# Feed-forward activations of an attention + ternary feed-forward layer on eight cores: transposes moved from TensorE to DMA transfers, and the first tile's quantizing moved ahead of the last block's normalizing

## What was changed

The transposes, pf_t and ScalarE's copies go. The sync engine issues a DMA transpose of f_xq into f_xT for each tile (turn_x), and four DMA transposes of quarters of f_gq into f_gT (turn_g; the last tile's go into the space of the gate weights). TensorE waits on the transfers' semaphores. On VectorE, the first tile's quantizing moves ahead of the last block's normalizing. On the sync engine, the loads of the second half of the up weights and of x rows 2 and 3 move from ahead of the last block's rc_d transfer to behind it.

```diff
     pf_g = [psum(ff, f"pf_g{i}") for i in range(2)]
     pf_u = [psum(ff, f"pf_u{i}") for i in range(2)]
-    pf_t = [psum(ff, f"pf_t{i}", BF16, 1024) for i in range(2)]
+    pf_x = [psum(ff, f"pf_x{i}") for i in range(2)]
     pf_d = [psum(ff, f"pf_d{i}") for i in range(2)]
     ff.close()
+    f_gT2 = f_wg.bitcast(BF16)[:, 0:2].rearrange("q b c n -> q (b c n)")
+    def g_rows(j):
+        return f_gT2 if j == NTT - 1 else f_gT
     def x_row(i):
...
         sy.wait_ge(t_h, 64)
         turn_h(1)
+        def turn_x(i):
+            sy.wait_ge(f_xqd, i + 1)
+            if i >= 2:
+                sy.wait_ge(f_u, (i - 1) * NIB)
+            sy.dma_start_transpose(out=f_xT[:, i % 2, :].rearrange("q (c n) -> q c n", n=128),
+                                   in_=f_xq[:]).then_inc(d_xt, 16)
+        def turn_g(j):
+            if j == NTT - 1:
+                sy.wait_ge(f_g, NTT * NIB)
+            elif j:
+                sy.wait_ge(f_dn, 2 * j)
+            for c in range(4):
+                o = slice(c * 1024, (c + 1) * 1024)
+                sy.wait_ge(f_gqd, 4 * j + c + 1)
+                sy.dma_start_transpose(out=g_rows(j)[:, o].rearrange("q (c n) -> q c n", n=128),
+                                       in_=f_gq[:, o]).then_inc(d_gt[c], 16)
         for n in range(NBK):
             if n == 28:
...
                 sy.dma_start(out=t16[:, 4 * g:4 * g + 4],
                              in_=sums[32 * g:32 * g + 1, :]).then_inc(d_t, 16)
-            if n == NBK - 1:
-                sy.wait_ge(t_s, 2 * NIT)
-                for ib in range(4, NIB):
-                    sy.dma_start(out=f_wu[:, ib], in_=wuq_h[:, ib]).then_inc(d_wu[ib], 16)
-                sy.wait_ge(t_av, NBT)
-                for i in range(2, 4):
-                    sy.dma_start(out=x_row(i),
-                                 in_=x_full[i * 128:(i + 1) * 128, :]).then_inc(d_x[i], 16)
             sy.wait_ge(v_rc, n + 1)
             if n:
...
             if n + 2 < NCH + 2:
                 load_raw(n + 2)
+        for ib in range(4, NIB):
+            sy.dma_start(out=f_wu[:, ib], in_=wuq_h[:, ib]).then_inc(d_wu[ib], 16)
+        for i in range(2, 4):
+            sy.dma_start(out=x_row(i),
+                         in_=x_full[i * 128:(i + 1) * 128, :]).then_inc(d_x[i], 16)
+        turn_x(0)
         sy.wait_ge(g_ah, NBK)
         sy.wait_ge(d_ah, 16 * NBK)
         for k in range(4):
             sy.dma_start(out=f_wd[:, 8 * k:8 * (k + 1)],
                          in_=wdq_h[:, 8 * k:8 * (k + 1)]).then_inc(d_wd[k], 16)
-        for i in range(2, NTT):
-            if i >= 4:
-                sy.wait_ge(d_y[i % 4], 16 * (i // 4))
-                sy.dma_start(out=x_row(i),
-                             in_=x_full[i * 128:(i + 1) * 128, :]).then_inc(d_x[i % 4], 16)
-            sy.wait_ge(f_op, 2 * (i - 1))
-            sy.dma_start(out=atl[:, i % 2], in_=at_d[i]).then_inc(d_atl[i % 2], 16)
+        for i in range(NTT):
+            if i >= 1:
+                turn_g(i - 1)
+            if i + 2 < NTT:
+                sy.wait_ge(f_op, 2 * (i + 1))
+                sy.dma_start(out=atl[:, i % 2], in_=at_d[i + 2]).then_inc(d_atl[i % 2], 16)
+            if i + 1 < NTT:
+                turn_x(i + 1)
+            if 4 <= i + 2 < NTT:
+                sy.wait_ge(d_y[(i + 2) % 4], 16 * ((i + 2) // 4))
+                sy.dma_start(out=x_row(i + 2),
+                             in_=x_full[(i + 2) * 128:(i + 3) * 128, :]
+                             ).then_inc(d_x[(i + 2) % 4], 16)
+        turn_g(NTT - 1)
...
                 mm.then_inc(f_op, 1)
-        def x_transpose(i):
-            k = TR_NO["x", i]
-            te.wait_ge(f_xqd, i + 1)
-            if k >= 2:
-                te.wait_ge(f_te, k - 1)
-            else:
-                te.wait_ge(v_sm, NBK)
-                te.wait_ge(v_at, NBK)
-            for c in range(8):
-                mm = te.transpose(pf_t[k % 2][:, c * 128:(c + 1) * 128],
-                                  f_xq[:, c * 128:(c + 1) * 128], idb[:])
-            mm.then_inc(f_tr, 1)
         out_proj(0)
         for i in range(NTT + 1):
             if i + 1 < NTT:
                 out_proj(i + 1)
-            if i == 0:
-                x_transpose(0)
             if i < NTT:
-                te.wait_ge(f_te, TR_NO["x", i] + 1)
+                te.wait_ge(d_xt, 16 * (i + 1))
                 for ib in range(NIB):
                     n = i * NIB + ib
...
                                        f_wu[:, ib, c], start=(c == 0), stop=(c == 7))
                     mm.then_inc(f_u, 1)
-            if i + 1 < NTT:
-                x_transpose(i + 1)
             if i >= 1:
                 j = i - 1
-                for c in range(4):
-                    k = TR_NO["g", j, c]
-                    te.wait_ge(f_gqd, 4 * j + c + 1)
-                    te.wait_ge(f_te, k - 1)
-                    for ic in range(8):
-                        o = c * 1024 + ic * 128
-                        mm = te.transpose(pf_t[k % 2][:, ic * 128:(ic + 1) * 128],
-                                          f_gq[:, o:o + 128], idb[:])
-                    mm.then_inc(f_tr, 1)
                 for eh in range(2):
                     te.wait_ge(f_x1, 2 * min(j + 2, NTT - 1) + eh + 1)
                     if j:
                         te.wait_ge(f_y, 2 * (j - 1) + eh + 1)
                     for ic in range(32):
                         if eh == 0 and ic % 8 == 0:
-                            te.wait_ge(f_te, TR_NO["g", j, ic // 8] + 1)
+                            te.wait_ge(d_gt[ic // 8], 16 * (j + 1))
                             if j == 0:
                                 te.wait_ge(d_wd[ic // 8], 16)
-                        mm = te.matmul(pf_d[eh][:], f_gT[:, ic * 128:(ic + 1) * 128],
+                        mm = te.matmul(pf_d[eh][:], g_rows(j)[:, ic * 128:(ic + 1) * 128],
                                        f_wd[:, ic, eh * 512:(eh + 1) * 512],
                                        start=(ic == 0), stop=(ic == 31))
...
                           scale=1.0).then_inc(f_std, 1)
-        def x_evac(i):
-            k = TR_NO["x", i]
-            ac.wait_ge(f_tr, k + 1)
-            if i >= 2:
-                ac.wait_ge(f_u, (i - 1) * NIB)
-            ac.copy(f_xT[:, i % 2, :], pf_t[k % 2][:]).then_inc(f_te, 1)
         std(0)
-        x_evac(0)
-        for i in range(NTT + 1):
-            if i < NTT:
-                for ib in range(NIB):
-                    n = i * NIB + ib
-                    ac.wait_ge(f_g, n + 1)
-                    if n >= 2:
-                        ac.wait_ge(f_gud, n - 1)
-                    ac.activation(f_sg[:, n % 2, :], pf_g[n % 2][:], AFT.Silu,
-                                  scale=f_sc[:, i % 2, 0:1]).then_inc(f_si, 1)
-                    if ib == 1 and i + 1 < NTT:
-                        std(i + 1)
-            if i + 1 < NTT:
-                x_evac(i + 1)
-            if i >= 1:
-                j = i - 1
-                for c in range(4):
-                    k = TR_NO["g", j, c]
-                    ac.wait_ge(f_tr, k + 1)
-                    if j:
-                        ac.wait_ge(f_dn, 2 * j)
-                    ac.copy(f_gT[:, c * 1024:(c + 1) * 1024], pf_t[k % 2][:]).then_inc(f_te, 1)
+        for i in range(NTT):
+            for ib in range(NIB):
+                n = i * NIB + ib
+                ac.wait_ge(f_g, n + 1)
+                if n >= 2:
+                    ac.wait_ge(f_gud, n - 1)
+                ac.activation(f_sg[:, n % 2, :], pf_g[n % 2][:], AFT.Silu,
+                              scale=f_sc[:, i % 2, 0:1]).then_inc(f_si, 1)
+                if ib == 1 and i + 1 < NTT:
+                    std(i + 1)
...
             v.drain()
             if i:
-                v.wait_ge(f_tr, TR_NO["x", i - 1] + 1)
+                v.wait_ge(d_xt, 16 * i)
             v.tensor_scalar(f_xq[:], f_d[:], -M23, None, ALU.add).then_inc(f_xqd, 1)
...
         x_one(0)
         stats(0)
+        quant_rows(0)
         normed(NBK - 1)
-        quant_rows(0)
         for i in range(NTT):
             if i >= 2:
...
                 v.drain()
                 if i:
-                    v.wait_ge(f_tr, TR_NO["g", i - 1, c] + 1)
+                    v.wait_ge(d_gt[c], 16 * i)
                 v.tensor_scalar(f_gq[:, c * 1024:(c + 1) * 1024], gc, -M23, None,
                                 ALU.add).then_inc(f_gqd, 1)
...
```

More of the change, by code:

```diff
@@ L56, in tile_after @@
     return r if r < NT else None
[L60 to L66, removed]
 def build_program():
@@ L239, in build_program @@
     f_var = sem("f_var"); f_std = sem("f_std"); f_xqd = sem("f_xqd")
-    f_tr = sem("f_tr"); f_te = sem("f_te")
+    d_xt = sem("d_xt"); d_gt = [sem(f"d_gt{i}") for i in range(4)]
     f_g = sem("f_g"); f_si = sem("f_si"); f_u = sem("f_u"); f_gud = sem("f_gud")
```

## The computation

```python
x  = L0_attn_x                                   # (4, 4096, 1024) f32
h  = einsum('bse,end->bsnd', layernorm(x), proj) # 16 heads of 64
q  = einsum('bsnd,ndh->bsnh', h, attn_weight)
w  = softmax(einsum('bsnh,brnh->bsnr', q, h) / 64)
v  = einsum('brnd,ndh->brnh', h, value_weight)
x  = x + einsum('bsnr,brnh->bsnh', w, v).reshape(b, s, -1) @ out_w.T + out_b
# feed-forward: weights to {-1,0,1} * scale, rows of the activations to 8-bit integers * scale
z  = layernorm(x)
g  = silu(bitlinear(z, w_gate)) * bitlinear(z, w_up)     # inner size 4096
x  = x + bitlinear(g, w_down)
```

## The kernel as it stood

| what | value |
|---|---|
| time, median of 3 | 3098.64 us |
| time of the profiled execution / its span | 3100.24 us / 3098.7 us (slowest core) |
| TensorE busy | 2997.2 us (97%) |
| VectorE, ScalarE, GpSimd busy | 2036.2 us (66%), 1861.3 us (60%), 279.8 us (9%) |
| granted TensorE clock, mean of a core | 0.992 to 0.998 |
| feed-forward matmuls in the chain, share of the span | pf_g 7%, pf_u 7%, pf_d (down) 7%, pf_d (output projection) 5% |
| copy of f_gT out of pf_t by ScalarE | 1013 ns for 128x1024; 1% of the chain |
| quantizing a quarter of the gate product on VectorE | 749 + 694 ns for 128x1024 |

### One profiled run, no edit

How to read it: one execution, slowest core, us unless ns; L and a number is a source line. 1 busy time by engine, 2 the same in 40 slices (tenths; PEclk the granted TensorE clock), 3 DMA queues, 4 the chain that set the end, 5 groups by cost and what they waited for, 6 DMA issues and landing times.

```text
span 3098.7 us, 77547 instructions; the slowest of 8 cores (3090.1 to 3098.7 us)
## 1 busy us (share of the span) xinstructions
PE 2997.2 (97%) x29229; PEld 1277.0 (41%) x29229; DVE 2036.2 (66%) x2421; ACT 1861.3 (60%) x2762; POOL 279.8 (9%) x249
## 2 busy tenths in 40 slices
PE   4999999999999999999999999999999999999998
PEld 2444433333333333333333333333444444444444
DVE  5556458778778778777777897788555354344452
ACT  3466558888888888888888767766222122122221
POOL 3000000000000000000000250001000000000000
PEclk8999999999999999999999999999999999999999
DMA  4577841242142141241332300111300100100000
GB/s 143 168 267 266 253 109 50 77 104 61 58 105 76 50 128 46 64 117 50 88 86 68 112 9 16 63 44 42 116 21 21 41 21 21 41 21 28 35 8 21
DMA packets 141609, 241.41 MB, mean 78 GB/s; under 512 B 100800, under 2 KB 100928, under 8 KB 135872
## 3 DMA queue, kind: packets, MB, share of 16 engines
q1 hardware_dynamic: 129088, 194.50, 21.4%
q0 software_dynamic: 12160, 41.95, 3.9%
HBM read 177.31 MB, written 42.07 MB: 71 GB/s over the span
## 4 chain that ended last, share of the span: by engine, by line
PE 90%; DVE 4%; ACT 2%; issue 2%; DMA 1%; SPq 0%; DVEq 0%; ACTq 0%; POOL 0%; POOLq 0%
PE ps L569 22%; PE av L582 22%; PE ph L547 11%; PE pf_g L668 7%; PE pf_d L701 7%; PE pf_u L676 7%; PE psm L606 7%; PE pf_d L635 5%; DVE wlo L951 3%; ACT f_gT L822 1%; ACT w L765 1%; PE pm L510 1%; DMA msks<-msk 1%; PE pth L485 0%; PE ptl L488 0%
## 5 line engine op out<-in xcount | busy, mean ns | idle before, releaser
L951 DVE TENSOR_TENSOR wlo<-w 128x1024 bf16<-128x1024 f32 x1024 | 1266.9, 1275 | 368.3 <-ACT w L765 364.6
L765 ACT ACTIVATE w<-ps,cb 128x512 f32<-128x512 f32 x2048 | 1242.6, 694 | 324.2 <-PE ps L569 314.6
L569 PE MATMUL ps<-qq,hb 64*128 64x512 bf16 x6144 | 755.6, 379 | 2.1 <-ACT w L765 1.5
L582 PE MATMUL av<-w,vv 128*32 128x512 bf16 x8192 | 563.8, 393 | 2.0 <-issue 2.0
L569 PEld LDWEIGHTS ps<-qq,hb 64*128 64x128 bf16 x6144 | 258.1, 94 | 471.1 <-issue 239.8
L809 ACT ACTIVATE f_sg<-pf_g,f_sc 128x512 f32<-128x512 f32 x128 | 87.9, 687 | 599.1 <-PE pf_g L668 599.0
L582 PE MATMUL av<-wlo,vv 128*32 128x512 bf16 x4096 | 323.3, 378 | 14.2 <-DVE wlo L951 10.5
L606 PE MATMUL psm<-w,onesb 128*32 128x512 bf16 x2048 | 329.1, 394 | 0.3 <-DVE sums L956 0.2
L582 PEld LDWEIGHTS av<-w,vv 128*32 128x32 bf16 x8192 | 173.5, 95 | 343.5 <-issue 221.0
L606 PE MATMUL psm<-wlo,onesb 128*32 128x512 bf16 x2048 | 307.7, 379 | 0.0
L668 PE MATMUL pf_g<-f_wg,f_xT 128*128 128x512 fp8e4 x1024 | 243.6, 381 | 1.4 <-ACT f_xT L798 1.4
(11 more groups left out here) (129 smaller groups left out, 2328.5 us busy)
## 6 DMA issues: line engine op xcount, KB each, us to landing
raw<-wgT SPq DMA_DIRECT2D x16, 2048.0 KB, 11.2
raw<-wuT SPq DMA_DIRECT2D x16, 2048.0 KB, 10.7
raw<-wdT SPq DMA_DIRECT2D x16, 2048.0 KB, 11.3
xa<-x_full SPq DMA_DIRECT2D x32, 512.0 KB, 11.9
h_d<-hst POOLq DMA_DIRECT2D x48, 256.0 KB, 8.6
hb<-h_d SPq DMA_DIRECT2D x6, 2048.0 KB, 10.6
rbc<-rc_d SPq DMA_DIRECT2D x64, 128.0 KB, 4.3
at_d<-ahl POOLq DMA_DIRECT2D x32, 256.0 KB, 2.9
```

What stands on the lines that cost most here:

```text
L569: mm = te.matmul(ps[2 * (it % 2) + hx][:], h[64 * hx:64 * hx + 64, hl, rc * 128:(rc + 1) * 128], q[64 * hx:64 * hx + 64, ql, sc * 512:(sc ...
L582: te.matmul(av[n % 2][32 * g:32 * g + 32, :], v[:, vl, rc, 32 * g:32 * g + 32], w[g // 2], start=(first and rc == 0), stop=(last and rc == ...
L765: ac.activation(w32[:, it % 4, 512 * hx:512 * (hx + 1)], ps[2 * (it % 2) + hx][:], AFT.Exp, bias=cb[:, p % 2, 2 * sc + hx:2 * sc + hx + 1] ...
L951: v.tensor_tensor(wlo[:, k, :], w32[:, k, :], w16[:, k, 1::2], ALU.subtract).then_inc(v_wl, 1)
```

## On the chip

Change in run time: -2.3%.

| | before | after |
|---|---|---|
| time, median | 3098.58 us | 3029.24 us |
| ratio after / before, 95% interval | | 0.9772, 0.9758 to 0.9786 |
| profiled execution's time / span of its slowest core | 3100.24 / 3098.7 us | 3028.97 / 3026.8 us |
| last copy of softmax sums to first gate matmul, mean of 8 cores | 27.1 us | 24.0 us |
| first gate matmul to the end of the span, mean of 8 cores | 885.5 us | 815.4 us |

The change made the kernel 69 us, 2.3%, faster. By the last two rows of the table, the feed-forward became 70.1 us shorter and the passage from attention to it 3.1 us; the attention stage ended at the same time in both (the last copy of the sums began at 2181.3 us before and 2181.7 us after, means of eight cores). These are means over the cores of one execution each; the slowest cores of the two executions differ by 71.9 us, the medians of the runs by 69.3 us.

A forecast was written before the change was run, and what follows sets the result against it. The prediction took TensorE to bound the feed-forward, its chain leaving the matmuls only for transposes: 3098.6 - 67 + 1 gives 3033 us, 2.1% faster, range 3023 to 3049 us.

The forecast's parts named there:

- The main cause: Feed-forward, between up and down matmuls: the change removes a gap of 4.27 us per tile in a period of 56.12 us.
- The sum of the gaps: Feed-forward: 14 gaps of 4.27 us, two of about 3.4 us, about 0.5 us behind tile 0; 67 us saved.
- The transfers have time: Sync engine's queue, feed-forward: a tile's DMA transposes have 38 us after a down projection before they are wanted, enough.
- The feared case: DMA queue: a quarter costs 5 us or more, transposes queue behind loads; about 3115 us; no separate chance given.
- The passage: Attention to feed-forward: quantizing stops waiting for rc_d (9.09 us), loads precede the first x transpose; gate start unchanged, within 4 us.
- the 1 us that its sum adds: Whole-kernel sum: 1 us added back after subtracting the 67 us saved, not assigned to any place by the prediction.

## Afterwards

### Why the prediction was right

The forecast was 3033 us, 2.1% faster; measured were 3029.24 us, 2.3% faster, ratio 0.9772 (0.9758 to 0.9786).

**The main cause.** Between the up and the down matmuls of each tile TensorE stood for 4.27 us on forty transposes and on ScalarE's copies of them, and this gap is gone: the period of a tile fell from 56.12 to 51.80 us, and the feed-forward, from the first gate matmul to the end, from 885.5 to 815.4 us in the mean of eight cores. Two runs show that this gap is the gain. With the gate product's transposes and copies alone put back on TensorE and ScalarE, 52.7 us of the 70.1 us came back. With the forty transposes put back as idle work that feeds nothing, 35.9 us came back. So about half of the gap was transposing, 2.23 us per tile; the other half, by difference, was waiting on two PSUM buffers to be copied out.

**The sum of the gaps.** 67 us were forecast for the feed-forward: 14 whole gaps of 4.27 us, two of about 3.4 us at the end and 0.5 us at the start. 70.1 us were measured. In the trace of the kernel before, the gaps of a core add up to 67.2 us in the mean, and the transposes of x behind the first tile to 0.5 us, so these terms were right. What the forecast left out is the clock. 1.4 us more are down matmuls that ran in part at the lower clock behind some gaps, shown below. 1.0 us more is at the start, where the first sixteen gate and up matmuls took 5.6 us before and 4.5 us after (means of eight cores), against 3.45 us at the full clock.

**x and the gate product.** The two parts alone do not add up to the whole: 52.7 us for the gate product and 5.6 us for x (its transposes and copies put back alone) are 58.3 of 70.1 us. Alone, the rounds cost 3.27 us (gate product) and 0.45 us (x), 3.72 us per tile; together they cost 4.27 us. The chain before shows the x copy ahead of the gate product's copies on ScalarE, and it holds one of the two PSUM buffers when the gate product's rounds begin. That is 14 x 0.55 = 7.7 us of the missing 11.8. About 1 us is in two gaps per core that were some 0.3 us or more longer than the others, 1.4 us are the falls of the clock behind gaps, and 1.7 us are the first gate and up matmuls, whose clock differed from kernel to kernel. x alone on TensorE gave a ratio of 0.9777, so moving x brings nothing that the time resolves.

**The transfers have time.** This step held throughout. The forecast saw 38 us between one down projection and the next in which the transfers can run. The four quarters held the queue for 6.9 us and were there 29 us before their use. For the last tile, where the forecast allowed 2 us of lateness, they were there 1.1 us early, and the 128 last down matmuls run in 27.64 us without a break. The feared case, a quarter that costs the queue as much as 1 MB, did not come: a quarter took 1.29 us, a 1 MB transpose 5.09.

**The passage.** Forecast was a start of the gate matmuls about where it was, give or take 4 us; it came 3.1 us earlier, 24.0 against 27.1 us after the last copy of the softmax sums. The size is inside the forecast, the reason is only in part the one it gave. It named the loads as a cost, ahead of the first x transpose in the queue, and that is there: this transfer took 5.9 us in the mean of eight cores where 3.1 are usual. It credited the new order on VectorE with freeing the quantizing from the wait for rc_d. It left out that moving the loads takes them away from rc_d, which then came back in 2.5 us instead of 9.1. With the loads moved, taking the order alone back left normalizing without a wait for rc_d; quantizing ended 1.4 us later on VectorE, and the first gate matmul began 0.5 us later, within the scatter of single executions; taking the loads' place back as well cost another 5.5 us. What the order is worth with the loads left in their old place was not tried.

By these means the forecast saw 3 us too little gain in the feed-forward and 4 us too little in the passage, if the 1 us that its sum adds stands for that: 7 us in all. That the median of the runs missed it by only 4 us is in part luck: the means come from one execution each, and the one before was itself 1.7 us over its median.

### What to carry to other kernels

Where an engine stops between two blocks of matmuls for small transposes that another engine must copy out of a few buffers, price the whole gap in the chain, not the busy time of the transposes: here the work was 2.23 of 4.27 us. A DMA transpose can take that place without a wait when the data are ready long before they are wanted, as here 29 us; so compare the queue time and landing of one piece with the time between producer and use, and look separately at the first and the last tile, which have little of it. In front of a short round trip through memory that something waits for, look at what large loads stand before it in the queue: here a 4 KB store took 2.5 us without and 9 to 10 us behind 3 MB of them.

### What the runs showed of the hardware

The granted clock fell behind some of the old gaps. The kernel before, its slowest core: in the chain of waits (start us, us, what) the down matmuls of one tile took 15.20 us, where 13.81 us are usual:

```profile
2677.93 0.89 PE pf_t L689 x8
2678.83 15.20 PE pf_d L701 x64
```

and the windows around it (stretch, its length, busy us of each engine with instructions, granted clock, DMA share, GB/s):

```profile
2660.00:2675.00 15.00, 14.88 (x81) 7.15 (x79) 7.49 (x12) 2.88 (x5) 0.00 (x0) 1.00 0.00 0
2675.00:2680.00 5.00, 3.28 (x28) 2.20 (x29) 4.32 (x11) 4.71 (x5) 0.00 (x0) 0.81 0.02 5
2680.00:2685.00 5.00, 5.00 (x21) 2.07 (x20) 2.69 (x4) 0.00 (x0) 0.00 (x0) 0.85 0.00 0
2685.00:2690.00 5.00, 5.00 (x25) 2.25 (x24) 0.75 (x1) 0.00 (x0) 0.00 (x0) 1.00 0.00 0
```

In the stretch of the gap TensorE was busy for 3.28 of 5 us; the granted clock's mean there is 0.81 and in the next 5 us 0.85, means of a part at the half level (1.2 GHz) and a part at the full one (2.4 GHz), and then it is full again. What set these gaps apart from the others, behind which the clock stayed full, the runs do not show. Five of the eight cores had one or two such tiles of 15.0 to 15.5 us, eight in all: 11.3 us more than usual, 1.4 us per core. In the changed kernel, which has no such gaps, the down matmuls had the same length in every tile, and between the first microseconds of the feed-forward and the end of the matmuls the granted clock stayed full on every core.

A transfer's time depended on what was queued before it. The store of the softmax sums landed 1.9 to 3.5 us after its issue on the eight cores of the changed kernel, and 8.6 to 11.5 us with the loads put back before it. The first transpose of x, issued behind those loads, landed after 3.4 to 8.9 us; on the slowest core the DMA engines were fully busy from 2205 to 2211 us while it was under way, moving 315 GB/s.
